# Statistics, evictions and crossed halves of a double depthwise convolution in a new order

### What does this kernel compute?

```
def _gn(v, G=32, eps=1e-05):
    g = v.reshape(B_, G, C_ // G, H_, W_)
    m = jnp.mean(g, axis=(2, 3, 4), keepdims=True)
    s = jnp.var(g, axis=(2, 3, 4), keepdims=True)
    return ((g - m) / jnp.sqrt(s + eps)).reshape(v.shape)
...
def _L0_conv_ref(x, w1, w3, w5, alpha):
    return alpha[0] * x + alpha[1] * dw1(x, w1) + alpha[2] * dw3(x, w3) + alpha[3] * dw5(x, w5)
...
x = x + _L0_conv_ref(_gn(x), ...)
x = x + _L1_conv_ref(_gn(x), w, b)    # one 3x3 kernel for all channels
```

### What does the change do?

PE's two statistics products for unit i + 2 stand later: the mean product before part 12 of channel 0 instead of part 1, the variance product before part 7 of channel 1 instead of part 7 of channel 0 (a channel of X has 15 parts of four matmuls). ACT's crossed half 0 follows the first batch of Y instead of the third, crossed half 1 the second instead of the fourth. DVE evicts Y's plain half 0 ahead of Y's statistics instead of behind them, and half 1 between their second and third batch instead of behind half 0. POOL's order is not touched. The first and the last periods keep the old order.

```diff
@@ PE
                 elif i < NU:
-                    conv(X, i, 0, None, i + 2 if i > 2 else None)
-                    conv(X, i, 1)
+                    conv(X, i, 0, None, i + 2 if i > 2 else None, 12, None)
+                    conv(X, i, 1, None, i + 2 if i > 2 else None, None, 7)
                     edge(X, i, 0)
                     edge(X, i, 1)
                     conv(X, i, 2)
@@ ACT
                     normalize(X, j + 1)
-                    normalize(Y, j - 1, (0, 1, 2))
+                    normalize(Y, j - 1, (0,))
                     cross_over(y, 0)
-                    normalize(Y, j - 1, (3,))
+                    normalize(Y, j - 1, (1,))
                     cross_over(y, 1)
+                    normalize(Y, j - 1, (2, 3))
@@ DVE
-            def y_stats(i):
+            def y_stats(i, batches=range(NB)):
                 dve.wait_ge(evac_done[X], CG * (i + 1))
-                for b in range(NB):
+                for b in batches:
                     st = stats_of(Y, i, b)
-                st.then_inc(stats_done, 1)
+                if b == NB - 1:
+                    st.then_inc(stats_done, 1)
@@ DVE, the loop
-                evacuate(Y, y - 1, 1)
+                if i == LAG + 1 or i > NU:
+                    evacuate(Y, y - 1, 1)
@@
                     if i + 2 < NU:
                         x_stats(i + 2, NB - 1)
-                    y_stats(i)
                 evacuate(Y, y, 0)
+                if i < NU:
+                    y_stats(i, (0, 1))
+                    evacuate(Y, y, 1)
+                    y_stats(i, (2, 3))
```

### What did one profiled run look like?

How to read it: one execution, slowest core, us unless ns; L and a number is a source line. 1 busy time by engine, 2 the same in 40 slices (tenths; PEclk the granted TensorE clock), 3 DMA queues, 4 the chain that set the end, 5 groups by cost and what they waited for, 6 DMA issues and landing times.

```text
span 418.3 us, 12579 instructions
## 1 busy us (share of the span) xinstructions
PE 316.0 (76%) x5206; PEld 273.3 (65%) x5206; DVE 318.7 (76%) x688; ACT 304.0 (73%) x372; POOL 262.3 (63%) x206
## 2 busy tenths in 40 slices
PE   2492868745979797979787789779797889897520
PEld 2371555624969797969676578667676579896410
DVE  7874889873778989878979687959797677699520
ACT  1317536099969999979997978987898879967220
POOL 6415335067867878877886767876686857856511
PEclk9997696995989999989999899998999899999665
DMA  7579496201786669675966699766877517701955
GB/s 154 158 190 262 134 200 133 74 3 47 192 213 181 186 184 214 168 216 172 230 181 180 192 209 213 201 188 176 195 184 195 161 49 207 197 22 48 275 157 150
DMA packets 113213, 70.01 MB, mean 167 GB/s; under 512 B 4732, under 2 KB 110084, under 8 KB 113156
## 3 DMA queue, kind: packets, MB, share of 16 engines
q1 hardware_dynamic: 106464, 65.90, 61.6%
q10 hardware_dynamic: 6692, 3.30, 3.1%
HBM read 41.10 MB, written 28.09 MB: 165 GB/s over the span
## 4 chain that ended last, share of the span: by engine, by line
SPq 30%; DVE 30%; DMA 13%; PE 11%; ACT 6%; issue 5%; ACTq 2%; POOL 1%; POOLq 0%; DVEq 0%
DVE xt L698 14%; DVE stats L642 11%; PE ps L378 10%; SPq L238 6%; SPq L264 5%; DMA edge_scratch<-gnX 4%; SPq L251 3%; SPq L304 3%; SPq L216 3%; DMA xt<-in_x_dram 3%; ACT gn_f L552 3%; SPq L224 2%; DMA haloX<-edge_scratch 2%; SPq L217 2%; SPq L221 2%
## 5 line engine op out<-in xcount | busy, mean ns | idle before, releaser
L378 PE MATMUL ps<-gnX,band 64*64 64x512 f16 x2880 | 188.6, 409 | 39.5 <-DVE xt L698 27.7
L378 PEld LDWEIGHTS ps<-gnX,band 64*64 64x64 f16 x2880 | 162.4, 189 | 61.6 <-issue 54.3
L698 DVE SCALAR_TENSOR_TENSOR xt<-ps,unscale,xt 128x512 f32<-128x512 f32 (+1 forms) x194 | 143.7, 748 | 46.5 <-PE ps L378 44.1
L868 POOL TENSOR_TENSOR gnX<-gn_f,gnX 128x768 f16<-128x768 f32 x60 | 92.7, 1545 | 55.9 <-ACT gnX L553 55.9
L642 DVE BATCH_NORM_STATS2 stats<-xt 128x6 f32<-128x384 f32 x256 | 121.2, 546 | 8.5 <-DMA xt<-in_x_dram 7.8
L552 ACT ACTIVATE gn_f<-xt,g_add,g_mul 128x768 f32<-128x768 f32 x120 | 122.0, 1017 | 5.0 <-DVE g_add L682 4.3
L868 POOL TENSOR_TENSOR gnY<-gn_f,gnY 128x768 f16<-128x768 f32 x60 | 92.7, 1545 | 31.1 <-ACT gnY L553 31.1
L378 PE MATMUL ps<-gnY,band 64*64 64x512 f16 x1728 | 105.9, 384 | 6.7 <-DVE xt L698 6.7
L378 PEld LDWEIGHTS ps<-gnY,band 64*64 64x64 f16 x1728 | 93.8, 187 | 14.2 <-issue 7.2
L877 POOL TENSOR_TENSOR xt<-xt,cross 128x512 f32<-128x512 f32 x47 | 61.6, 1313 | 49.6 <-ACT cross L562 49.5
L562 ACT ACTIVATE cross<-ps,unscale 64x512 f32<-64x512 f32 x94 | 64.2, 683 | 31.0 <-PE ps L378 29.4
(11 more groups left out here) (78 smaller groups left out, 96.5 us busy)
## 6 DMA issues: line engine op xcount, KB each, us to landing
out_dram<-xt SPq DMA_DIRECT2D x56, 384.0 KB, 4.8
xt<-in_x_dram SPq DMA_DIRECT2D x48, 384.0 KB, 5.8
band<-diag_scratch SPq DMA_DIRECT2D x48, 160.0 KB, 2.8
haloX<-edge_scratch SPq DMA_DIRECT2D x32, 185.2 KB
xt<-in_x_dram SPq DMA_DIRECT2D x20, 192.0 KB, 4.3
xt<-in_x_dram ACTq DMA_DIRECT2D x12, 192.0 KB, 4.9
out_dram<-xt SPq DMA_DIRECT2D x12, 192.0 KB, 3.7
haloY<-edge_scratch SPq DMA_DIRECT2D x30, 55.5 KB
```

The lines of the kernel that those rows point to most:

```text
L378: mm = nc.tensor.matmul(ps[to, c, half, :], weights(rows, half), moving(rows, half), start=first, stop=last)
L698: ev = nc.vector.scalar_tensor_tensor(out=here, in0=ps[frm, c, half, :].rearrange("h (b w) -> h b w", b=NB), scalar=unscale[rows, at:at + ...
L868: nc.gpsimd.tensor_tensor(gn_lo[s][:, i % 2, :, b, :, PAD:PAD + W].rearrange("p e c w -> p c e w"), gn_f[:, f_slot(s, i, b), :, :, :], gn_ ...
```

### How long did it take before?

| what | value |
|---|---|
| time, median of 2 (lowest to highest) | 419.47 us (418.81 to 420.13) |
| the profiled execution's own time | 420.15 us |
| its span | 418.3 us |
| busy, share of span | PE 76%, DVE 76%, ACT 73%, POOL 63% |
| chain that ended last, by engine | SPq 30%, DVE 30%, DMA 13%, PE 11%, ACT 6%, issue 5% |
| mean granted TensorE clock | 0.914 |

### Faster or slower?

Run time went up by 3.5%.

The changed kernel took 435.66 us (median of 11 runs, 431.15 to 441.78) beside 421.05 us for the kernel before (10 runs, 415.95 to 426.46) on the same chips. The ratio is 1.035, 95% interval 1.029 to 1.041. The profiled execution has a span of 432.4 us, where before had 418.3 us, a difference of 14.1 us.

What follows compares the result with a forecast made beforehand. Two PE waits bound the kernel: for DVE's eviction (20.3 us) and X's halo (11.3 us). Of the 1.8 us gap about 0.5 us a period stays, 6 to 7 us in 13 periods, giving 413 us, range 404 to 424.

Steps and rivals of the forecast that it cites:

- PE's gap at X's first channel: PE's wait at the start of X's channel 0 for DVE's eviction, 20.3 us over 11 periods, would be removed.
- X's normalisation: In X's convolution, it would start about 7.6 us after the period's first matmul instead of 4.2.
- its last low part: X's last low part would end near 18 us into the period instead of 13.3, POOL's crossed additions in its way.
- the wait for X's halo: PE's wait before X's edge product would grow to about 2.3 us each period.
- the new loop over X's edges: Normalisation, edges, halo and PE behind it would close over two periods at some 42.5 us, 21.2 a period.
- about 0.5 us a period stays as gain: Of PE's 1.8 us gap, about 0.5 us a period would be kept, 6 to 7 us in 13 periods.
- a halo wait in every period: Halo wait passes 2.8 us every period, granted clock falls, about 1 us a period lost: 429 us; slower had chance 0.14.

### Why was the prediction wrong?

The forecast was 413 us, 404 to 424, most likely a small gain; measured were 435.66 us, 3.5% above the kernel before.

**The main cause.** Y's low parts are complete later in the period, and SyncE's queue, which issues its DMAs in a fixed order, starts its rounds late behind them. Its waits for them between 100 and 340 us grew from 2.4 to 7.5 us. In the light round, a late one that carries no loads or stores of units, they end 9.0 us behind PE's first matmul of X instead of 1.3 us, and the queue sits idle for 9.2 us instead of 3.6 us. ACT's new order alone, with nothing else changed, took 428.91 us beside 420.94 us, 8.0 us of the 14.6 us that the whole change costs; in it ACT waits for PE's edge product of Y with one batch of Y done instead of three. When Y's edges in the changed kernel no longer waited for POOL's low part, the cost fell from 14.6 to 6.6 us (425.65 beside 419.04), while the same edit left the kernel before where it was (419.70). The two overlap, so they are not to be added; either shows a little over half of the cost.

**Point by point.**

- That PE's gap at X's first channel would go: right. It fell from 20.3 us to 0.8 us between 100 and 340 us.
- That X's normalisation would start 7.6 us and its last low part end near 18 us behind the period's first matmul: right in size. The trace has 8.05 us and 18.3 us (245.83 + 1.54 less 229.03).
- That the wait for X's halo would grow to 2.3 us a period: too small. It is 3.1 us (30.9 us over 10 waits).
- That the new loop over X's edges would take 21.2 us a period (its terms, 18, 11.9 and 12 us over two periods, add up to 41.9 us and not to the 42.5 us stated): the changed kernel with its stores cut to one row takes 21.3 us a round, but the chain there goes through Y's low parts as well, which the forecast had no term for. The agreement is in part luck. With its full stores the changed kernel takes 22.9 us a round (ten rounds, 124.55 to 354.00 us).
- That of the gap "about 0.5 us a period stays as gain": this is the step that failed, in two ways. First, it set 21.2 us against the period of 21.8 us in the kernel before, as if the engines and PE's gap made up the latter. They do not: with the stores cut to one row, the kernel before kept its gap (25.2 us over 11 periods), and its rounds took 20.6 us instead of 21.9 us, 403.39 us in all. So 1.3 us of the period came from SyncE's queue and its transfers; the engines' own loop, gap included, was already shorter than 21.2 us. With the stores cut in both, 21.3 us stand against 20.6 us, and the changed kernel is the slower one, 409.70 us against 403.39 us. Removing the gap freed nothing. Second, the sum puts what ACT's new order does to Y's edges at nothing, and that order alone cost 8.0 us.
- That the time could end on the other side by a halo wait in every period: the wait grew, but it reached 2.8 us in only six of its ten cases. Behind these six (2.8 to 4.5 us) TensorE's granted clock fell to its lower level, 1.2 GHz; behind the other four (1.5 to 2.2 us) it did not. The price did not come through the clock, though: the kernel before has five such falls between 100 and 340 us, two of them behind waits of 2.3 us for DVE, and from 99.6 to 320 us the granted clock averages 0.95 in the changed kernel and 0.96 before (means over the whole execution 0.908 and 0.914). The forecast of 429 us for that case was nearer than the main one, for a partly wrong reason.

The page before held the clue. SyncE's queue had 30% of the chain, as much as any engine, and its timeline from 211.85 to 234.54 us shows one DMA behind the other. The Trainium skill, page "Perfetto Trace Analysis", section "What 'DMA-bound' means", lists the issuing sequencer among the things that can bind, seen as a track of solid DMA slices. The trace of the kernel before comes near that: the queue's slices fill 200 of the 240 us from 100 to 340 us.

In the changed kernel ACT waited up to 4.3 us for PE before a crossed half between 100 and 340 us (4.27 us at 297.42 us), with Y's batches behind it; in the kernel before it was up to 3.0 us, with one batch behind. The Trainium skill, page "TensorE: Matmul & The Clock Gate", section "Architectural detail: the array is 16× 32×32, not 1× 128×128", says that ScalarE works its queue strictly in order; the trace agrees, for no batch was taken ahead in those 4.27 us.

**What the parts do to each other.** The evictions between the statistics and the later products, without ACT's part, took 445.79 us beside 420.94 us: ACT then ends the crossed half so late that PE waits some 2.6 us for it in ten of the periods from 100 to 340 us. So ACT's part is what makes the rest bearable, and it is also what makes Y's low parts late.

**What stays open.** The cost of 1.7% that remains when Y's edges do not wait for POOL was not divided further, and later X edges behind the later statistics are not ruled out as a part of it. Y's last batch on ACT is still late there, since the light round takes 20.62 us instead of 16.87 us, but how much of that is ACT's order and how much the later statistics no run tells. Nor does a run tell whether the stores lengthen the period by the order of the queue or by the load of the transfers. A kernel with POOL's crossed additions moved behind Y's last low part was not tried.

### What carries over to other kernels?

Before a gap on an engine is counted as gain, ask what paces the period: a queue that issues DMAs in a fixed order can be the pace with every engine idle for about a quarter of the span or more (PE and DVE are 76% busy here), and then gaps on engines can be slack. Thin the transfers once and look which gaps stay; the period that is left is nearer to the engines' own (20.6 us here instead of 21.9 us), and a change has to beat that one.

When a wait is moved ahead of ready work on an in-order engine, price all that stands behind it, up to the next user on another queue: here two crossed halves before three batches made another convolution's edges late, and through them the halo of the first.

### What did the runs show of the hardware?

A store of a pair on SyncE's queue took nearly as long to issue when it moved one row of a half instead of 64: 0.79 us instead of 0.87 us on average (100 to 340 us). What became shorter were the small stores of X's edges: 0.27 us instead of 0.42 us for the first kind (L216) and 0.26 us instead of 0.35 us for the second (L217). In the kernel before, the first of them in a round, which stands right behind four stores of pairs or behind loads, took 0.25 to 1.48 us; the same instruction a few places later took 0.26 us:

```profile
268.90 1.46 SPq L216 DMA_DIRECT2D edge_scratch<-gnX  x1
270.40 0.77 SPq L217 DMA_DIRECT2D edge_scratch<-gnX  x1
...
272.37 0.26 SPq L216 DMA_DIRECT2D edge_scratch<-gnX  x1
```

With the stores cut to one row that first one took at most 0.36 us, behind loads as well. So in these runs the length of an issue in this queue depended more on what was issued ahead of it than on its own size. Why was not tested.
